# Handing the next image's four transfers to SyncE in a vision-transformer block

**Trace summary.** One profiled execution on the slowest core, in us unless ns is written; L12 is line 12 of the kernel. 1 busy time (PEld: TensorE's weight loads), 2 busy tenths in 40 slices (PEclk: granted clock), 3 DMA queues, 4 the chain that ended last, 5 costly groups with the idle time before them and its releaser, 6 DMA issues.

```text
span 4751.3 us, 86649 instructions
## 1 busy us (share of the span) xinstructions
PE 3822.8 (80%) x26016; PEld 2339.9 (49%) x26017; DVE 3469.6 (73%) x5710; ACT 2906.0 (61%) x5965; POOL 1161.4 (24%) x1002
## 2 busy tenths in 40 slices
PE   3796969969597796968969698795978969698876
PEld 1553636546364453635536364463635536364545
DVE  4786868768687786867768687786867768687872
ACT  2764838657384664837657385674847658385753
POOL 1022231223213122230222212132231222312225
PEclk9897979979799897979989798897989989799986
DMA  5202021020301212012020300212012020200001
GB/s 75 33 22 42 17 47 21 22 42 26 49 14 28 42 27 42 20 31 27 24 37 23 44 14 19 36 29 35 19 22 30 23 34 22 41 12 19 11 24 28
DMA packets 392608, 139.02 MB, mean 29 GB/s; under 512 B 308079, under 2 KB 383035, under 8 KB 392120
## 3 DMA queue, kind: packets, MB, share of 16 engines
q10 hardware_dynamic: 230400, 51.38, 9.3%
q1 hardware_dynamic: 130472, 53.08, 4.6%
q0 software_dynamic: 31248, 28.48, 2.3%
HBM read 91.60 MB, written 60.40 MB: 32 GB/s over the span
## 4 chain that ended last, share of the span: by engine, by line
PE 57%; DVE 18%; issue 10%; ACT 7%; ACTq 5%; SPq 1%; POOL 1%; DVEq 1%; DMA 0%; POOLq 0%
PE ps L710 18%; PE ps L675 16%; ACTq L843 5%; PE ps L554 5%; PE ps L652 4%; PE ps L640 3%; PE ps L568 3%; PE ps L583 3%; ACT att L971 2%; PE ps L730 2%; DVE att L1332 2%; ACT th L861 2%; DVE att L1334 2%; DVE st L1089 1%; PE ps L613 1%
## 5 line engine op out<-in xcount | busy, mean ns | idle before, releaser
L1334 DVE TENSOR_TENSOR att<-att 128x785 f16<-128x785 f32 x1600 | 1557.3, 977 | 252.2 <-ACT att L971 178.1
L971 ACT ACTIVATE att<-ps 128x785 f32<-128x785 f32 x1600 | 1315.9, 828 | 409.3 <-issue 225.2
L710 PE MATMUL ps<-att,v 128*128 128x393 f16 (+1 forms) x6400 | 1341.9, 332 | 83.3 <-DVE att L1334 67.6
L675 PE MATMUL ps<-kA 128*128 128x393 f16 (+1 forms) x3200 | 1075.6, 336 | 321.1 <-ACT att L971 268.0
L517 POOL DMA_INDIRECT out_dram<-fo,fidx x560 | 675.7, 1207 | 2660.2 <-DVE fo L1374 2506.6
L675 PE MATMUL ps<-kB,kA 128*128 128x393 f16 (+1 forms) x3200 | 1077.8, 337 | 0.0
L1332 DVE CAST att<-att 128x785 f16<-128x785 f32 x960 | 549.8, 573 | 393.9 <-ACT att L971 323.3
L710 PEld LDWEIGHTS ps<-att,v 128*128 128x128 f16 x6400 | 578.5, 98 | 520.0 <-DVE att L1334 145.7
L968 ACT ACTIVATE att<-ps 128x785 f16<-128x785 f32 x640 | 530.7, 829 | 205.5 <-PE ps L675 199.8
L675 PEld LDWEIGHTS ps<-kA 128*128 128x128 f16 x3200 | 316.6, 99 | 574.6 <-ACT att L971 288.4
L505 POOL DMA_INDIRECT expert_records<-rec,slot x400 | 417.4, 1043 | 433.4 <-DVE slot L1264 316.4
(11 more groups left out here) (191 smaller groups left out, 3591.8 us busy)
## 6 DMA issues: line engine op xcount, KB each, us to landing
frec<-expert_records SPq DMA_DIRECT2D x70, 528.0 KB
xpa<-in_x_dram ACTq DMA_DIRECT2D x32, 784.0 KB, 12.8
xpb<-in_x_dram ACTq DMA_DIRECT2D x32, 784.0 KB, 14.8
out_dram<-rec SPq DMA_DIRECT2D x16, 768.0 KB
out_dram<-fo,fidx POOLq DMA_INDIRECT x560
expert_records<-rec,slot POOLq DMA_INDIRECT x400
expert_records<-fillrec POOLq DMA_DIRECT2D x1, 2112.0 KB, 19.1
flat<-in_L_ffn_w_dram SPq DMA_DIRECT2D x2, 512.0 KB
```

Of the source, the lines that this page charges most:

```text
L675: last = nc.tensor.matmul(dst, kA[:, P * m:P * m + P], keys[:, u * UQ + off:u * UQ + off + n], start=keys is kA, stop=keys is kB)
L710: last = nc.tensor.matmul(dst, v3[:, m, 0:2 * D], part[:, k % HR, off:off + n], start=m == 0 and part is eh, stop=m == NT - 1 and part is el)
L971: nc.scalar.activation(e32[:, g % ER, :], pair(2 * (g % 2)), ACT.Exp, scale=float(D) ** -0.5, accum_out=rs[:, m, u:u + 1]).then_inc(s_exp, 1)
L1334: nc.vector.tensor_tensor(el[:, g % HR, :], e32[:, g % ER, :], eh[:, g % HR, :], ALU.subtract).then_inc(s_el, 1)
```

**Starting point.**

| quantity | value |
|---|---|
| runs, median (lowest to highest) | 4754.59 us (4742.78 to 4760.29) |
| profiled execution, its own time | 4753.03 us |
| its span in the trace | 4751.3 us |
| TensorE matmul busy | 3822.8 us (80%) |
| VectorE busy | 3469.6 us (73%) |
| ScalarE busy | 2906.0 us (61%) |
| chain that ended last: TensorE, VectorE, issue, ScalarE | 57%, 18%, 10%, 7% |
| the same chain, line 843, transfers given out by ScalarE | 5% |
| image transfers given out by ScalarE | 32 into `xpa`, 32 into `xpb`, 784 KB each |
| issue to landing of an image transfer, least, median, most | 7.8, 14.0, 30.2 us |
| first matmul of the kernel | 64.09 us, released by VectorE line 1076 |
| granted TensorE clock, 411 to 427 us, 427 to 445 us, 470 to 560 us | 0.50, 0.86, 1.00 |

**Reference program.**

```python
def tok(x, W1, b1, W2, b2, W3, b3):
    t = unfold3x3(x)                                   # [B, 3136, 576]
    h1 = relu(t @ W1 + b1)
    s = sigmoid(h1 @ W2 + b2)
    return (t * s) @ W3 + b3                           # [B, 3136, 64]

def attn(n):                                           # n: [B, 3137, 64]
    return softmax(n @ n.T / sqrt(64)) @ n

h = concat([cls_tok, tok(x)], axis=1)
h = h + attn(layernorm(h))
h = h + experts(layernorm(h))                          # top-1 of 8, capacity 1.25 T / 8
```

**Modification.** The function `load_image` goes from ScalarE's program to SyncE's, with the same four transfers and the same semaphore. For image 0 SyncE gives them out after the weights; for image b + 1 it does so after it has waited for the last product of image b, and before it waits for the scattered records. ScalarE's two waits before the load go away with it. The last image is taken out of SyncE's loop, since nothing is loaded after it.

```diff
@@ SyncE
+            def load_image(b):
+                img = x[bass.ds(b, 1), :, :, :].rearrange("a c h w -> (a c) h w")
+                for dst in (xpa[0:C, 1:1 + H, 1:1 + W], xpa[C:P, 0:H, 1:1 + W],
+                            xpb[0:C, 1:1 + H, 1:1 + W], xpb[C:P, 1:1 + H, 0:W]):
+                    sp.dma_start(dst, img).then_inc(s_pad, 16)
+            def next_image(b):
+                sp.wait_ge(s_prod, b * (NCP * KT) + NCP * KT)
+                load_image(b + 1)
+            sp.wait_ge(s_border, 1)
+            load_image(0)
             sp.wait_ge(s_fill, 16)
             load_pair(0, 1)
+            next_image(0)
             load_pair(2, 0)
             load_pair(4, 1)
             write_rows(0)
-            with sp.Fori(1, B) as b:
+            with sp.Fori(1, B - 1) as b:
+                next_image(b)
                 sp.wait_ge(s_scat, b * (16 * NT))
                 load_pair(b * 4 + 2, 0)
                 load_pair(b * 4 + 4, 1)
                 write_rows(b)
+            sp.wait_ge(s_scat, (B - 1) * (16 * NT))
+            load_pair((B - 1) * 4 + 2, 0)
+            load_pair((B - 1) * 4 + 4, 1)
+            write_rows(B - 1)
@@ ScalarE
-            def load_image(b):
-                ...
-                    act.dma_start(dst, img).then_inc(s_pad, 16)
@@ ScalarE, attention
                 high_parts(b, 1)
-                if more:
-                    act.wait_ge(s_conv, (b + 1) * NCP)
-                    act.wait_ge(s_prod, (b + 1) * (NCP * KT))
-                    load_image(b + 1)
                 for g in range(STEPS):
@@ ScalarE, start
-            act.wait_ge(s_border, 1)
-            load_image(0)
```

More of the change, by code:

```diff
@@ L836, in _ @@
                 act.sem_inc(start, FROM)
-            def load_image(b):
-                img = x[bass.ds(b, 1), :, :, :].rearrange("a c h w -> (a c) h w")
-                for dst in (xpa[0:C, 1:1 + H, 1:1 + W], xpa[C:P, 0:H, 1:1 + W],
-                            xpb[0:C, 1:1 + H, 1:1 + W], xpb[C:P, 1:1 + H, 0:W]):
-                    act.dma_start(dst, img).then_inc(s_pad, 16)
             def relu(t, c):
```

**Effect.** The edit saved 3.8% of the run time.

The changed kernel took 4576.23 us (median of three runs, 4573.24 to 4578.04). Its time is 0.9624 of that before, with a 95% interval of 0.9597 to 0.9651. That is faster by 178 us, and well short of the 229 us that were forecast.

A forecast was written before the change was run, and what follows sets the result against it. The prediction took ScalarE's giving out of transfers as the only bound where the change acts. From 4755 us it took 15 x 15.5 = 232 us for the heads and added 3 us at the start: 4526 us, range 4500 to 4555 us.

The forecast's parts named there:

- What bounds the heads: At 15 heads of attention, ScalarE's giving out of four transfers delays the first exponential; removing it saves about 15.5 us each.
- A slower issue or landing there costs nothing: On SyncE, between images: it has room, and the image isn't needed before step 97, so slower transfers cost 0 us.
- Every head like the last one: At attention heads: all should look like the last image's, cast at 4409.63 us, first exponential at 4410.58 us, no gap.
- The clock brings no gift: At the heads: no gain from the granted clock, since the head without transfers is followed by the same 0.86.
- The start: Before the first matmul: SyncE issues image 0 after the weights, landing at about 65 us against 64.09 us; adds 3 us.
- The strongest other way: Token stage's end and attention's start: moved transfers delay records' scatter and late keys 15 us a head, 3 at start; 4758 us.

**Why the prediction was wrong.**

The forecast was 4526 us, from 4500 to 4555; the kernel took 4576.23 us, against 4754.59 us before. The direction was right and the size was not.

**What bounds the heads: right.** The forecast said that ScalarE's giving out of the four transfers, 16.2 us long, held up the first exponential at 15 heads of attention and was worth 15.5 us at each. With the transfers given out by SyncE and held back until the eighth group of scores, the kernel took 4510.86 us. That is 4754.6 - 4510.9 = 244 us less than before, and less the 10.4 us of the start, 233 us, or 15.6 us a head.

**"A slower issue or landing there costs nothing": this step failed.** It looked only at when the image is needed and not at what its packets run beside. Given out by SyncE as soon as the last product is done, they start at 376.19 us at the second head. They run over the moment at which VectorE and TensorE go back to the first instruction of their loops over images and their next instructions are fetched. VectorE's hole on the chain was 5.64 us there, against 2.73 us where the same transfers came later, and TensorE was idle for 6.14 against 3.77 us. The two jumps lie one behind the other, as TensorE's last transposition before its jump needs VectorE's first result after its own, so both delay the first exponential. This is the main cause of the missing time. Moving the transfers behind that moment took the kernel from 4576.2 to 4510.9 us, 65 us or 4.7 us at each of 14 heads; cutting each to one row, with the moment left as it was, gave 4505.6 us. Writing out the first turn of the loops, so that the second head had the transfers but no jump back, brought its first exponential 6.79 us behind the key copy (ScalarE's copy of the first group of keys), against 13.71 us.

That the idle stretches are fetches of instructions is seen in the packets of the DMA queues. At every one of the 14 jumps a packet of an instruction queue starts while the engine stands still, and with the first turn written out there is none around the second head. With quiet DMA engines that packet starts 0.4 to 0.7 us after VectorE stops, and with the image's transfers running in the changed kernel 2.3 to 3.5 us after; the packet's own time is 0.4 us in both. The trace doesn't name the engine that a fetch belongs to; that is read from the times. Two things stay open: what holds the fetch back before it starts, and up to 2.5 us that ScalarE stood in the changed kernel at some heads when both its cast and the first scores were done. In the kernels with image 0 handed back or the first turn written out there was no such extra wait.

The Trainium skill, page "Runtime: NRT & Kernel Launch", section "Instruction fetch mechanics", says that a taken branch to a target outside the present window forces a DMA fetch of that page before the engine can go on. The traces agree: before the change, without the image's transfers beside it, VectorE was idle for 2.3 us and more and TensorE for 3.4 to 3.8 us at every jump back, and neither had such a hole where the loop is entered or left. The Trainium skill, page "DMA: Bandwidth & Descriptors", section "Queues, rings and completion order", says that each DMA engine takes its queues in turn, a packet at a time. No run here shows that turn-taking.

**"Every head like the last one": not quite.** The last image's head was taken as the model for all. It is the one head that no loop turns over into and that loads nothing, and its first exponential comes 6.79 us behind the key copy, where heads with a turnover and quiet DMA engines take 9.2 us. The 15.5 us survived this, because they were taken from ScalarE's rows at the second head. But the warning was in the trace before: TensorE was idle for 3.45 us before its first scores at the second head, marked issue, and not at the last.

**The clock brings no gift: not quite.** Over the 18 us behind the first exponential of the second head the granted clock was 0.86 before the change (427 to 445 us) and 0.93 after it (396 to 414 us). Over the whole span it rose from 0.900 to 0.918, and the same 26,016 matmuls kept TensorE busy for 3804.8 us in place of 3822.8 us. With the transfers moved it was 0.85 behind the first exponential of the sixth head (1468 to 1486 us), and the matmuls took 3814.5 us, so part of this belongs to the changed kernel alone. What the 18 us were worth to the kernel was not measured.

**The start: wrong sign.** The forecast added 3 us, as if SyncE would give out the weights as slowly as before, until 34.8 us, and the image behind them. But before the change ScalarE's image transfers (9.48 to 42.6 us) ran beside the weights, and the last two of these took 12.44 us to give out, against 6.77 us when they had the DMA engines to themselves. VectorE could then use the weights at 30.68 us in place of 41.30 us, and the image, given out by 44.5 us, landed by 53.7. The first matmul came 10.4 us sooner. With only image 0 handed back to ScalarE and the other transfers moved behind the turnover, the kernel took 4516.64 us against 4505.02 us beside it: a gain of 11.6 us, where the forecast had a loss. In the changed kernel itself handing image 0 back gave 4577.81 us (4575.39 to 4592.85), too wide a scatter to show it.

**The sum with terms from the traces:** the mean wait from the key copy to the first exponential at the 14 heads with a jump was 24.5 us before, 9.3 us with the transfers moved and 14.3 us in the changed kernel, and at the first head it fell by 14.8 us. So 4754.6 - 14.8 - 14 x (24.5 - 9.3) + 14 x (14.3 - 9.3) - 10.4 = 4587 us. That is 10 us above the measured time, and those 10 us are not placed; the shorter busy time of TensorE has that sign and size, but no run tests it. The large terms are the 15.2 us gained and the 5.0 us lost again at a head.

**The strongest other way.** It named the right kind of trouble, transfers beside the end of the token stage holding something back, but put it on the records' scatter and the late keys, and priced it at 15 us a head. The scatter's instructions grew only from 1043 to 1059 ns in the mean, and the next key copy came 3.35 us behind the first exponential of the second head before and after. What was held back were the next instructions of the loops, and the price was a third of that.

**What to carry to other kernels.**

Before a transfer is moved to an earlier and seemingly free moment, look at what the engines do then that uses the DMA engines without being a transfer of the kernel. Idle time marked "issue" at a loop's line is such a place, the packets of the instruction queues in that stretch show it, and a wait of a few steps on the queue that gives out the transfer avoids the collision. Take as the model for "the same without the cost" a stretch with the same control flow: a first or last turn that is written out of the loop lacks the jump back.

**What the runs showed of the hardware that was not expected.**

- At a jump back VectorE was idle between two instructions for 2.3 to 2.6 us and TensorE for 3.4 to 4.0 us with quiet DMA engines (about 20% busy, 61 GB/s), and in the changed kernel for 4.95 to 5.8 and 5.3 to 6.8 us with the image's four transfers running (187 GB/s). Even the quiet ones are left in the fastest kernel here: 9.2 - 6.8 = 2.4 us a head.
- The fetch at a jump shows as one packet of an instruction queue. It took about 0.4 us at VectorE's jump and 1.1 to 1.4 us at TensorE's. The image's traffic hardly lengthened it, but in the changed kernel it started 2.3 to 3.5 us after the engine's last instruction, and 0.4 to 1.4 us after it with quiet DMA engines.
- The same four transfers of 784 KB beside the attention steps cost nothing measurable: with and without them most heads were 269.6 us apart.
- Giving out four transfers of this shape held ScalarE or SyncE for 15.8 to 17.1 us at the second and sixth heads, and SyncE for 2.4 us when each carries one row of 56 pixels a channel in place of 56.
